# The stage between the two edge layers, by groups of five node tiles, with three buffers and four stored rows

## The diff under test

VectorE now works by groups of five tiles: `front(g)` does the division, the bias, the moments and the variance of group g, `norm(g)` the reciprocal and the five normalized tiles. The order is front 0, front 1, norm 0, front 2, norm 1, and so on. ScalarE takes one root a group. The normalized tile, both PSUM tiles and the ReLU's output have three buffers, the stored rows four, with a semaphore for each. The product comes two turns behind the transpose. All loops are unrolled. The amount of arithmetic is the same.

```diff
--- before.py
+++ after.py
@@ -1630,19 +1630,25 @@
 
     with ExitStack() as st:
         sb, sem = alloc(st), sems(st)
+        TURNS, ROWSETS, LAG = 3, 4, 2
+        groups = [range(t, t + GROUP) for t in range(0, NT, GROUP)]
         h1, gat_w = sb("h1", [P, NT, C]), k["gat2_w"]
-        bias_b, hn = sb("gnn_b1_b", [P, C]), sb("on", [P, C])
+        bias_b, hn = sb("gnn_b1_b", [P, C]), sb("on", [P, TURNS, C])
         g_col, b_col = sb("g_col", [P, CC]), sb("b_col", [P, CC])
         rden = sb("rden", [P, NT, HEADS1])
         halves, gap, mv = sb("halves_o", [P, NT, 6]), sb("gap_o", [P, NT]), sb("mv_o", [P, NT, 2])
         std, rstd = sb("std_o", [P, NT]), sb("rstd_o", [P, NT])
-        rT = sb("rT", [P, 2, CC, P])
-        tabrow = sb("tabrow2", [P, C + 2])
-        ps_t = st.enter_context(nc.psum_tensor("ps_t", [P, 512], F32))
-        ps_h = st.enter_context(nc.psum_tensor("ps_h", [P, 512], F32))
+        rT = sb("rT", [P, TURNS, CC, P])
+        tabrow = sb("tabrow2", [P, ROWSETS, C + 2])
+
+        def pt(name):
+            return st.enter_context(nc.psum_tensor(name, [P, 512], F32))
+        ps_t = [pt(f"ps_t{y}") for y in range(TURNS)]
+        ps_h = [pt(f"ps_h{y}") for y in range(TURNS)]
         b_in, own_s, var_set, std_set, on_set = (sem(n) for n in ("mid_in", "mid_own", "mid_var", "mid_std", "on_set"))
         bias_in, one_set = sem("mid_bias_in"), sem("mid_one")
-        turned, rT_set, h_done, row_set, h_out, row_out = (sem(n) for n in ("mid_turned", "rT_set", "mid_h", "row2_set", "h2_out", "row2_out"))
+        turned, rT_set, h_done, row_set, own_set = (sem(n) for n in ("mid_turned", "rT_set", "mid_h", "row2_set", "ed2_set"))
+        row_out = [sem(f"row2_out{y}") for y in range(ROWSETS)]
         with nc.Block() as block:
             @block.sync
             def _(sp):
@@ -1650,81 +1656,111 @@
                 with nc.allow_non_contiguous_dma(reason="a bias of a few hundred values, one a partition"):
                     sp.dma_start(g_col[:], a["L0_gnn_ln_g"].rearrange("(c p) -> p c", p=P)).then_inc(b_in, 16)
                     sp.dma_start(b_col[:], a["L0_gnn_ln_b"].rearrange("(c p) -> p c", p=P)).then_inc(b_in, 16)
-                sp.sem_inc(row_out, 16)
                 sp.wait_ge(one_set, 1)
-                with sp.Fori(0, NT) as t:
+                for t in range(NT):
                     sp.wait_ge(row_set, t + 1)
-                    sp.dma_start(table2[bass.ds(t * P, P), :], tabrow[:]).then_inc(row_out, 16)
-                sp.wait_ge(row_out, 16 * (NT + 1))
+                    sp.dma_start(table2[t * P:(t + 1) * P, :], tabrow[:, t % ROWSETS, :]).then_inc(row_out[t % ROWSETS], 16)
+                for y in range(ROWSETS):
+                    sp.wait_ge(row_out[y], 16 * len(range(y, NT, ROWSETS)))
 
             @block.vector
             def _(dve):
                 own = Steps(dve, own_s)
                 link = own.link
-                dve.memset(tabrow[:, C + 1:C + 2], 1.0).then_inc(one_set, 1)
+                dve.memset(tabrow[:, :, C + 1:C + 2], 1.0).then_inc(one_set, 1)
                 link(dve.tensor_scalar(rden[:], acc[:, :, C:C + HEADS1], 1e-30, None, ALU.max))
                 link(dve.reciprocal(rden[:], rden[:]))
                 dve.wait_ge(bias_in, 16)
-                aggregate(dve, own, HEADS1, h1, acc, rden, bias_b)
-                moments(dve, own, h1, halves, gap, mv)
-                dve.tensor_scalar(rstd[:], mv[:, :, 1], EPS, None, ALU.add).then_inc(var_set, 1)
-                dve.wait_ge(std_set, 1)
-                link(dve.reciprocal(rstd[:], std[:]))
-                with own.loop(NT, 0) as t:
-                    dve.wait_ge(turned, t + 1)
-                    dve.tensor_scalar(hn[:], tile_of(h1, t), mv[:, bass.ds(t, 1), 0:1].rearrange("p o c -> p (o c)"),
-                                      rstd[:, bass.ds(t, 1)], ALU.subtract, ALU.mult).then_inc(on_set, 1)
+
+                def front(g):
+
+                    ts = slice(groups[g][0], groups[g][-1] + 1)
+                    at = h1[:, ts, :]
+                    link(dve.tensor_tensor(at.rearrange("p t (h d) -> p t h d", h=HEADS1),
+                                           acc[:, ts, 0:C].rearrange("p t (h d) -> p t h d", h=HEADS1),
+                                           rden[:, ts, :].unsqueeze(3).to_broadcast([P, GROUP, HEADS1, C // HEADS1]), ALU.mult))
+                    link(dve.tensor_tensor(at, at, bias_b[:].unsqueeze(1).to_broadcast([P, GROUP, C]), ALU.add))
+                    for t in groups[g]:
+                        own.did(dve.bn_stats(halves[:, t, :], h1[:, t, :]))
+                    own.settle()
+                    from_halves(dve, own, halves[:, ts, :], gap[:, ts], mv[:, ts, :])
+                    dve.tensor_scalar(rstd[:, ts], mv[:, ts, 1], EPS, None, ALU.add).then_inc(var_set, 1)
+
+                def norm(g):
+
+                    ts = slice(groups[g][0], groups[g][-1] + 1)
+                    dve.wait_ge(std_set, g + 1)
+                    link(dve.reciprocal(rstd[:, ts], std[:, ts]))
+                    for t in groups[g]:
+                        if t >= TURNS:
+                            dve.wait_ge(turned, t - TURNS + 1)
+                        dve.tensor_scalar(hn[:, t % TURNS, :], h1[:, t, :], mv[:, t, 0:1], rstd[:, t:t + 1],
+                                          ALU.subtract, ALU.mult).then_inc(on_set, 1)
+                for g in range(len(groups)):
+                    front(g)
+                    if g >= 1:
+                        norm(g - 1)
+                norm(len(groups) - 1)
 
             @block.scalar
             def _(act):
-                act.wait_ge(var_set, 1)
-                act.activation(std[:], rstd[:], ACT.Sqrt).then_inc(std_set, 1)
+                def root(g):
+
+                    ts = slice(groups[g][0], groups[g][-1] + 1)
+                    act.wait_ge(var_set, g + 1)
+                    act.activation(std[:, ts], rstd[:, ts], ACT.Sqrt).then_inc(std_set, 1)
+
+                def relu(t):
+
+                    act.wait_ge(turned, t + 1)
+                    if t >= TURNS:
+                        act.wait_ge(h_done, t - TURNS + 1)
+                    for c in range(CC):
+                        act.activation(rT[:, t % TURNS, c, :], ps_t[t % TURNS][:, c * P:(c + 1) * P], ACT.Relu, bias=b_col[:, c:c + 1],
+                                       scale=g_col[:, c:c + 1]).then_inc(rT_set, 1)
+
+                def outputs(t):
+
+                    act.wait_ge(h_done, t + 1)
+                    if t >= ROWSETS:
+                        act.wait_ge(row_out[t % ROWSETS], 16 * (t // ROWSETS))
+                    act.activation(tabrow[:, t % ROWSETS, 0:C + 1], ps_h[t % TURNS][:, 0:C + 1], ACT.Copy).then_inc(row_set, 1)
+                    act.activation(k["ed2"][:, t, :], ps_h[t % TURNS][:, C + 1:C + 2], ACT.Copy).then_inc(own_set, 1)
+                root(0)
                 act.wait_ge(b_in, 32)
-                act.sem_inc(h_out, 1)
-
-                def relu(t, y):
-
-                    act.wait_ge(turned, t + 2)
-                    for c in range(CC):
-                        act.activation(rT[:, y, c, :], ps_t[:, c * P:(c + 1) * P], ACT.Relu, bias=b_col[:, c:c + 1],
-                                       scale=g_col[:, c:c + 1]).then_inc(rT_set, 1)
-
-                def outputs(t):
-                    act.wait_ge(h_done, t + 1)
-                    act.wait_ge(row_out, 16 * (t + 1))
-                    act.activation(tabrow[:, 0:C + 1], ps_h[:, 0:C + 1], ACT.Copy).then_inc(row_set, 1)
-                    act.activation(k["ed2"][:, bass.ds(t, 1), 0], ps_h[:, C + 1:C + 2], ACT.Copy).then_inc(h_out, 1)
-                relu(0, 0)
-                with act.Fori(0, NT // 2) as i:
-                    for y in range(2):
-                        relu(i * 2 + y + 1, 1 - y)
-                        outputs(i * 2 + y)
-                outputs(NT - 1)
+                for t in range(NT + LAG):
+                    if t < NT and t % GROUP == 0 and t // GROUP + 1 < len(groups):
+                        root(t // GROUP + 1)
+                    if t < NT:
+                        relu(t)
+                    if t >= LAG:
+                        outputs(t - LAG)
 
             @block.tensor
             def _(pe):
-                pe.sem_inc(turned, 1)
-                pe.sem_inc(rT_set, 2)
-
                 def turn(t):
+
                     pe.wait_ge(on_set, t + 1)
-                    pe.wait_ge(rT_set, 2 * t + 2)
+                    if t >= TURNS:
+                        pe.wait_ge(rT_set, CC * (t - TURNS + 1))
                     for c in range(CC):
-                        last = pe.transpose(ps_t[:, c * P:(c + 1) * P], hn[:, c * P:(c + 1) * P], k["ident"][:])
+                        last = pe.transpose(ps_t[t % TURNS][:, c * P:(c + 1) * P], hn[:, t % TURNS, c * P:(c + 1) * P], k["ident"][:])
                     last.then_inc(turned, 1)
 
-                def product(t, y):
```

(39 more changed lines are left out.)

## The computation

```python
def _L0_gnn_ref(x, edge_index, W1, a1_src, a1_dst, b1, ln_g, ln_b, W2, a2_src, a2_dst, b2):
    ...
    h = _gat(x, src, dst, W1, a1_src, a1_dst, b1, HEADS, HID, True)
    h = jax.nn.relu(_layernorm(h, ln_g, ln_b))
    out = _gat(h, src, dst, W2, a2_src, a2_dst, b2, 1, D_OUT, False)
    return out

def _gat(x, src, dst, W, a_src, a_dst, b, heads, ch, concat):
    h = (x @ W).reshape(n, heads, ch)
    es = (h * a_src).sum(-1)
    ed = (h * a_dst).sum(-1)
    e = jax.nn.leaky_relu(es[src] + ed[dst], SLOPE)
    ...
```

## Where the time went without the edit

| | |
|---|---|
| time, median of 3 runs | 2253.98 us (2253.43 to 2254.11) |
| profiled execution, its own time | 2252.63 us, span 2250.9 us |
| first instruction of the stage on VectorE | at 1006.30 us |
| first normalized tile | at 1033.91 us |
| last copy of the stage on ScalarE | at 1107.80 us |
| first gather of the second edge layer | at 1112.48 us |
| granted TensorE clock over the span | 0.788 |

### Profiler output for the unedited kernel

One profiled execution on the slowest core, in us unless ns is written; L12 is line 12 of the kernel. 1 busy time (PEld: TensorE's weight loads), 2 busy tenths in 40 slices (PEclk: granted clock), 3 DMA queues, 4 the chain that ended last, 5 costly groups with the idle time before them and its releaser, 6 DMA issues. The chain is left out here.

```text
span 2250.9 us, 30173 instructions
## 1 busy us (share of the span) xinstructions
PE 1614.0 (72%) x8214; PEld 1061.9 (47%) x8214; DVE 1358.4 (60%) x3877; ACT 647.2 (29%) x2130; POOL 1023.4 (45%) x1023
## 2 busy tenths in 40 slices
PE   6568885057777777764427797898897871699996
PEld 6456652034444444433314465565564551665654
DVE  8797788267877777774236646556555566522322
ACT  2224420045664466442200111122111110123332
POOL 3001210677777777500177775566555100055553
PEclk9789996566787777775657788898788875589998
DMA  3111210444445444600355444444434209023332
GB/s 116 71 66 68 94 56 2 131 124 124 124 125 143 124 124 123 104 3 26 102 173 163 143 128 118 124 113 122 122 108 117 32 13 322 15 54 56 54 58 32
DMA packets 112086, 220.46 MB, mean 98 GB/s; under 512 B 30830, under 2 KB 73116, under 8 KB 108732
## 3 DMA queue, kind: packets, MB, share of 16 engines
q0 software_dynamic: 53952, 133.20, 24.5%
q1 hardware_dynamic: 38550, 63.88, 8.7%
q10 hardware_dynamic: 19430, 21.51, 2.9%
HBM read 190.98 MB, written 28.47 MB: 97 GB/s over the span
## 5 line engine op out<-in xcount | busy, mean ns | idle before, releaser
L937 POOL DMA_INDIRECT rows_h<-table,src_col x840 | 833.5, 992 | 613.0 <-POOLq L125 255.1
L1225 PE MATMUL ps_o<-rows_h,to_dst 128*128 128x260 f32 (+1 forms) x1680 | 617.9, 488 | 157.6 <-DVE acc L1081 89.3
L1081 DVE TENSOR_TENSOR acc<-acc,ps_o 128x260 f32 (+1 forms) x840 | 355.3, 423 | 267.8 <-PE ps_o L1225 217.9
L1225 PEld LDWEIGHTS ps_o<-rows_h,to_dst 128*128 128x128 f32 x1680 | 339.4, 231 | 330.7 <-issue 193.0
L1131 ACT ACTIVATE rows_h<-rows_h 128x64 f32<-128x64 f32 x1260 | 301.7, 332 | 0.0
L1063 DVE TENSOR_SCALAR to_dst<-iota_row,dst_col,weight 128x128 f32<-128x128 f32 x420 | 143.7, 355 | 21.6 <-issue 14.8
L1844 POOL DMA_INDIRECT out<-y_out,into_i x56 | 88.4, 1579 | 107.9 <-DVE y_out L1985 87.6
L1057 DVE TENSOR_SCALAR to_dst<-iota_row,dst_col 128x128 f32<-128x128 f32 x420 | 118.5, 292 | 17.6 <-issue 13.9
L1836 POOL DMA_INDIRECT by_run<-routed_rows,from_i x56 | 54.9, 981 | 139.7 <-DVEq L1967 123.0
L2089 PE MATMUL ps_xt<-ffn_w,xgT 128*128 x224 | 108.2, 606 | 0.7 <-ACT xgT L2017 0.7
L1484 ACT ACTIVATE mix_gT<-ps_up,mix_b_col 128x512 f32<-128x512 f32 (+1 forms) x56 | 36.0, 642 | 241.4 <-PE ps_up L1576 241.4
(11 more groups left out here) (495 smaller groups left out, 2590.4 us busy)
## 6 DMA issues: line engine op xcount, KB each, us to landing
dst_b<-dst_row SPq DMA_DIRECT2D x24, 1120.0 KB, 6.3
rows_h<-table,src_col POOLq DMA_INDIRECT x840, 2.8
lo_b<-lo_row SPq DMA_DIRECT2D x20, 640.0 KB, 3.9
ffn_w<-in_L_ffn_W ACTq DMA_DIRECT2D x2, 4096.0 KB, 30.3
mix_xg<-xn_rows ACTq DMA_DIRECT2D x12, 514.0 KB, 4.3
table<-tabrow POOLq DMA_DIRECT2D x25, 130.0 KB, 2.6
table<-tabrow SPq DMA_DIRECT2D x25, 129.0 KB, 2.3
xn_rows<-by_run POOLq DMA_DIRECT2D x5, 642.5 KB, 4.9
```

The lines of the kernel that those rows point to most:

```text
L937: pool.indirect_dma_start(rows[:, t % ROWS, :], None, table, bass.IndirectOffsetOnAxis(k["src_col"][:, t:t + 1], 0)).then_inc(gathered[t / ...
L1081: dve.tensor_tensor(at, at, ps_o[t % OUTS][:, 0:W], ALU.add).then_inc(S["added"], 1)
L1225: pe.matmul(ps_o[t % OUTS][:, 0:W], to_dst[:, t % RING, :], rows[:, t % ROWS, :], start=True, stop=True).then_inc(S["summed"], 1)
```

## Timing with the edit

Faster: a run takes 2.2% less time than it did.

The kernel takes 2203.89 us (2201.65 to 2205.87, four runs) against 2253.7 us before; the ratio is 0.9783, with a 95% interval of 0.9771 to 0.9795. The profiled execution took 2203.26 us with a span of 2201.5 us.

The account below looks back on a forecast made before the run. Bound taken: a chain through single buffers, then TensorE. Start at 1021.5 us, 52 us of tiles, 3.5 us idle and 1.5 us last copy gave about 1079 us, 29 us earlier; less 2 us, 2227 us, range 2215 to 2237 us.

Parts of the forecast that it names:

- the chain through single buffers bounds the loop: Loop between the layers: ScalarE's copy waits 1.75 us for the previous row's store, TensorE for ScalarE; 2.96 us a tile.
- what the stage saves comes off the whole: The stage between the layers stands alone between two barriers, so its forecast 29 us earlier last copy shortens the kernel.
- The feared loss: Second edge layer: some 30 us more at the low clock, giving back all the gain, 2258 us; slower had chance 0.02.
- the start: Ahead of the loop: two fronts of 5.7 us put the first normalized tile at about 1021.5 us, 12.4 us earlier.
- a denser TensorE will hardly be granted more: Loop between the layers: the clock still changes between both levels, so 2.1 us a tile, 52 us in all.
- the deduction for issue delays and for the next layer's clock: 2 us taken off the gain for the unrolled code's issue delays and the second edge layer's clock.
- the price of a tile at the high clock: TensorE in the loop: four matmuls and two transposes take about 1.35 us a tile net of overlap.
- the three remaining fronts run under TensorE's work: VectorE's fronts after the first two overlap TensorE's loop, with 3.5 us of idle while front 2 is done.
- The prediction's best case: High clock throughout, VectorE's front and norm of some 9 us a group binding: last copy at 1066 us, 42 us earlier.
- the lower end of the range: The fastest kernel time in the forecast range, 2215 us.
- The 12.4 us of earlier start: Ahead of the loop: two fronts by groups bring the first normalized tile to about 1021.5 us, 12.4 us earlier.
- the unrolling: Unrolled loops: issue delays of their code, part of the 2 us taken off the gain with the second edge layer's clock.

## Looking back

### Why the prediction was right on the direction and too small by half

**The main cause.** The loop between the layers ran at 2.9 us a tile because the single buffers made each store's round, and behind it the handing over of the one product tile, part of every turn. With four stored rows and three tiles of each kind TensorE no longer waits for them, and is then granted the high clock most of the time: in a kernel with the whole front done first, as before, and only these buffers, the product two turns behind the transpose, and unrolling, the loop took 31 us at a granted clock of 0.90, where it had taken 74 us at 0.66, and the kernel took 2206.81 us. That is all but 3 to 4 us of the 49.8 us, a rest that the two ratios (0.9798 and 0.9783) don't tell apart. Each part is needed: with one stored row put back the kernel took 2235.99 us and the copies waited 38.4 us for stores; with the single tiles and the lag of one put back and four rows kept it took 2224.26 us.

**Right: the chain through single buffers bounds the loop, and what the stage saves comes off the whole.** The prediction read the bound from the copy's wait of 1.75 us for the store and from TensorE's wait for ScalarE. Both waits, 38.0 and 18.9 us in the loop, are gone, and of the 49.4 us that the span lost, the stage from the denominators' reciprocal to its last row copy lost 45.4 us (100.9 to 55.5). The feared loss, the next layer at the low clock, did not come: from that layer's first gather to the last stage it was 741.7 us for 744.7 us, and six other traces with that layer as it is had 741.4 to 745.0 us.

**Right: the start.** Forecast at 1021.5 us, it was 1020.64 us, as a front took 5.8 us (forecast 5.7).

**Wrong: "a denser TensorE will hardly be granted more".** This is the step that failed. The prediction took 2.1 us a tile, 52 us in all, since the loop before already went between both clocks with TensorE idle for a third of the time. Measured are 34.6 us of TensorE time, 1.4 us a tile; and 41.1 us from the first normalized tile to the last row copy (1020.64 to 1061.73), idle gaps included, where 57.5 us were forecast; that alone is 16.4 us. The granted clock rose from 0.66 to 0.84. In the kernel with the whole front done first, whose TensorE had no pause, it was 0.50 up to 1038 us and 1.00 from 1040 us to the end of the loop at 1064 us. That this is cause and not chance was shown by giving TensorE unused matmuls in the idle time ahead of the loop: the first two products then took 1.14 and 1.04 us, without them 2.09 and 1.92 us, at the same place of the program. Two kernels, with 22 and with 38 such matmuls, gave the same two durations, in one traced execution each. With one stored row put back, TensorE paused in each turn again and had a clock of 0.69. So the pauses of the loop before kept the clock low, and taking them out paid twice: of the 33 us that the loop is shorter (74 to 41), 17.5 us are matmuls that keep TensorE busy for less time (52.04 to 34.56) and 15.5 us are less standing still. This split is read off the two traces; no kernel changed the clock alone over the whole loop.

Of the 23 us that the forecast was short of, 17 are in the stage, whose last copy came at 1062.0 us and not at 1079 us. Some 2 are the deduction for issue delays and for the next layer's clock, which did not come, and the rest are the hand-over and the next layer's 3.0 us.

The Trainium skill, "TensorE: Matmul & The Clock Gate", Part 1, says that the throttled state is the default and that "activity releases the throttle". The trace of the kernel after agrees: 0.50 in the idle stretch from 1010 to 1020 us ahead of the loop, 1.00 in the unbroken work from 1051 to 1061 us.

**Wrong: the price of a tile at the high clock.** The prediction took 1.35 us, from the rows' durations of 1.11 and 0.38 us less some overlap. The true spacing is 1.09 us. The loop before had shown a part of it: a product started at 1050.90 us and the transposes behind it at 1051.85 us, so 0.95 us for the four matmuls by start to start, where their duration is 1.11 us. The transposes' own step, 0.21 us from their start to the next product's (1054.33 to 1054.54) against a duration of 0.38 us, shows in the kernel after.

**Half right: the three remaining fronts run under TensorE's work.** TensorE waited 0.9, 2.7 and 2.4 us for them, 6.0 us for 3.5 us forecast. So groups 0 to 2 go by VectorE, with 8.0, 8.4 and 9.7 us from one group's first normalized tile to the next (forecast 9 us), and the last two by TensorE, 15.1 us from 1046.66 us to the last row copy. The prediction's best case, the high clock throughout with VectorE's 9 us a group as the bound, which is 45 us for all five, had the last copy at 1066 us; it came 4 us earlier at a mean clock of 0.84, since only three groups go by VectorE. So the lower end of the range was too high. The 12.4 us of earlier start, which the prediction booked but for 3.5 us, are worth little: with one group of 25 the loop started 12.0 us later and ended 2.1 us later. Behind the two longer pauses, of 2.7 and 2.4 us, TensorE also had the low clock for a while, with 1.93 us for a product at 1037.93 us where it takes 1.04 us otherwise; behind the pause of 0.9 us it kept the high one.

**Wrong in sign: the unrolling.** The prediction took off 2 us, in part for issue delays of the unrolled code. With all else put back, the kernel with the unrolled loops alone took 2246.7 us, ratio 0.9977 (0.9968 to 0.9987), a gain of 3 to 7 us. The store's issue lay on the chain, and with a constant address it came 0.42 us behind the start of the row's copy and not 0.58 us, which fits 2.79 us a tile for 2.88 us. How much of that is left once four rows take the store off the chain was not measured.

The rest of the 49.4 us are 3.0 us in the next layer and 0.4 us ahead of the stage, which lie within what one trace differs from another, and 0.7 us in the hand-over.

### What to carry to other kernels

Where a small loop makes TensorE wait for a store or a copy in each turn, look at two gains of more buffers: the wait itself, and the matmuls at the other clock level, here 1.04 us for a product and not 2.06 us. Ask whether a low clock is the symptom of pauses, and price a steady stream by the spacing of starts in the densest stretch of the trace, not by adding durations. Once the stream is dense, an earlier start that brings new pauses is worth little: twelve microseconds of it gave two to three.

### What the runs showed of the hardware

A store of one row buffer of 129 KB took 2.2 to 2.4 us from issue to landing by the median of its 25 stores in every kernel (single ones 1.9 to 4.1 us), whether one was under way at a time or several; with one stored row put back that is most of the 2.78 us a tile. The Trainium skill, "DMA: Bandwidth & Descriptors", Anatomy of one DMA, puts most of the fixed cost of a transfer that GpSimd issues to completion and not to setup. The stores here are issued by SyncE, and the runs show only the sum.

The granted clock can outlast a pause and fall later. These are the first transposes behind the two longer pauses of the kernel after, and those of the next tile:

```profile
1037.45 0.69 PE L1747 MATMUL ps_t<-ident,on 128*128 128x128 f32 x2 [2.69 <-DVE on L1697]
...
1047.13 0.44 PE L1747 MATMUL ps_t<-ident,on 128*128 128x128 f32 x2 [2.39 <-DVE on L1697]
...
1048.93 0.63 PE L1747 MATMUL ps_t<-ident,on 128*128 128x128 f32 x2
```

And the clock in windows of the same kernel:

```profile
1037.00:1041.00 4.00, 3.55 (x11) 2.96 (x12) 2.13 (x6) 2.01 (x7) 0.00 (x0) 0.57 0.03 8
1041.00:1045.00 4.00, 3.73 (x21) 2.84 (x19) 3.93 (x6) 3.63 (x14) 0.00 (x0) 1.00 0.31 106
1047.00:1051.00 4.00, 3.87 (x12) 3.04 (x13) 1.55 (x6) 2.04 (x6) 0.00 (x0) 0.57 0.10 33
1051.00:1061.00 10.00, 10.00 (x55) 8.56 (x54) 2.06 (x5) 9.33 (x35) 0.00 (x0) 1.00 0.30 106
```

Behind the wait of 2.7 us the low level is there at once, with 0.69 us for two transposes. Behind the wait of 2.4 us two take 0.44 us, the high level, and only those at 1048.93 us take 0.63 us. So slow matmuls need not stand right behind the pause that goes before them, and a reader who looks for the cause at the slow row can find TensorE busy there.
